# Reordered conversions and clips, and first products by 512 columns, in a gated attention and quantised FFN block

### Which function is being tuned?

```python
x = x + jnp.tanh(g_xattn[0]) * xattn(_layernorm(x), ctx, ctx, Wq, Wk, Wv)
x = x + jnp.tanh(g_ffn[0]) * ffn(_layernorm(x), clip_x, clip_down, w_gate, w_up, w_down)

def _act_fake_quant(x, clip_factor):       # one scale for the whole tensor
    scale = jax.nn.sigmoid(clip_factor) * jnp.max(jnp.abs(x)) / QMAX
    return jnp.clip(_ste_round(x / scale), -QMAX - 1.0, QMAX) * scale
def ffn(x, ...):
    xq = _act_fake_quant(x, clip_x[0])
    gate = jnp.einsum('bsh,ih->bsi', xq, _weight_fake_quant(w_gate))
    up = jnp.einsum('bsh,ih->bsi', xq, _weight_fake_quant(w_up))
    h = _act_fake_quant(jax.nn.silu(gate) * up, clip_down[0])
    return jnp.einsum('bsi,hi->bsh', h, _weight_fake_quant(w_down))
```

### What does the change do?

Behind the first inverse scale VectorE converts and clips the first 512 columns, then converts and clips the next 512; before, both conversions stood ahead of all clips. TensorE makes gate and up of the first 512 columns and then gate and up of the next 512; before, the gate of 1024 columns and then the up. GpSimd makes the small `gu_scale` first and waits for two clips before its conversion of 1024 elements a partition. The banks of two transposed batches are exchanged. Behind the second inverse scale, VectorE clips the first part of step 0 directly behind its conversion, likewise the second part; ScalarE converts 6 slots of step 1 instead of 7 and VectorE 5 instead of 4; GpSimd's conversion for step 2 waits for two clips instead of one.

```diff
@@ -46,7 +46,7 @@
 WARM_BEFORE_MAX = 2
 WARM_AT_BARRIER2 = 7
 FIRST_SLOTS = 6
-SECOND_ACT_SLOTS = 7
+SECOND_ACT_SLOTS = 6
 THIRD_ACT_SLOTS = 7
 
 
@@ -150,7 +150,7 @@
         ps = stack.enter_context(nc.psum_tensor("ps", [P, 8, CH], F32))
         U, V0, V1, SC, AT, X2, RB, WT = range(8)
         VB = (V0, V1, WT, V0, V1, WT, V0, V1)
-        TB = (U, V0, V1, SC, X2, WT, AT, RB)
+        TB = (U, V1, V0, SC, X2, WT, AT, RB)
         TURN_ORDER = (0, 1, 2, 4, 5, 3, 6, 7)
 
         def bank(n):
@@ -417,13 +417,14 @@
                                                    inverse2(b)[:, t:t + 1], -1.0, ALU.mult, ALU.mult)
                 last.then_inc(xn2_ready, 1)
 
-            pool.wait_ge(act_inv_done, 1)
-            pool.wait_ge(xn2T_ready, 2)
-            nc.gpsimd.tensor_scalar(xq_i16[:, :, 2 * CH:3 * CH], xn2T[:], act_inv[:, 0:1], 1.0, ALU.mult,
-                                    ALU.mult).then_inc(xq_int_pool, 1)
             pool.wait_ge(act_scale_done, 1)
             nc.gpsimd.tensor_scalar(gu_scale[:].rearrange("p s n -> p (s n)"), wscale[:].rearrange("p s n -> p (s n)"),
                                     act_scale[:, 0:1], 1.0, ALU.mult, ALU.mult).then_inc(gu_scale_done, 1)
+            pool.wait_ge(act_inv_done, 1)
+            pool.wait_ge(xn2T_ready, 2)
+            pool.wait_ge(xq_ready, KT)
+            nc.gpsimd.tensor_scalar(xq_i16[:, :, 2 * CH:3 * CH], xn2T[:], act_inv[:, 0:1], 1.0, ALU.mult,
+                                    ALU.mult).then_inc(xq_int_pool, 1)
 
             for i in range(FULL):
                 pool.wait_ge(silu_done[1], i + 1)
@@ -436,7 +437,7 @@
                                     ALU.mult).then_inc(out_scale_done, 1)
             pool.wait_ge(act_inv_done, 2)
             for c in (2, 3):
-                pool.wait_ge(hq_ready, c - 1)
+                pool.wait_ge(hq_ready, 2)
                 nc.gpsimd.tensor_scalar(hq_i16[c % HQ_BUFS][:, THIRD_ACT_SLOTS:, :],
                                         hid[:, THIRD_ACT_SLOTS:, c * P:(c + 1) * P], act_inv[:, 1:2], 1.0, ALU.mult,
                                         ALU.mult).then_inc(hq_int_pool, 1)
@@ -611,11 +612,16 @@
             def up_banks_read(half):
                 return hid_done[0] if half == 0 else up_out_done
 
-            def gate_input(half, c, k):
-                if half == 0:
-                    pe.wait_ge(xq_ready, KT * c + k + 1)
-                elif k == 0:
-                    pe.wait_ge(xq_ready, 2 * KT + c + 1)
+            def first_hidden():
+                for c in range(2):
+                    for g, done in enumerate((gate_done[0], up_done[0])):
+                        for k in range(KT):
+                            if g == 0:
+                                pe.wait_ge(xq_ready, KT * c + k + 1)
+                            last = nc.tensor.matmul(bank(2 * g + c), wguT[:, 0, g, k, :],
+                                                    xq[:, k, c * CH:(c + 1) * CH], start=(k == 0), stop=(k == KT - 1))
+                        if c == 1:
+                            last.then_inc(done, 1)
 
             def hidden(i, half):
                 for g, (read, done) in enumerate(((gate_banks_read(half), gate_done[half]),
@@ -624,8 +630,8 @@
                         pe.wait_ge(read, i)
                     for c in range(2):
                         for k in range(KT):
-                            if i == 0 and g == 0:
-                                gate_input(half, c, k)
+                            if i == 0 and g == 0 and k == 0:
+                                pe.wait_ge(xq_ready, 2 * KT + c + 1)
                             col = (2 * half + c) * CH
                             last = nc.tensor.matmul(bank(4 * half + 2 * g + c), wguT[:, i, g, k, :],
                                                     xq[:, k, col:col + CH], start=(k == 0), stop=(k == KT - 1))
@@ -633,9 +639,12 @@
 
             for i in range(FULL):
                 for half in range(2):
-                    if i == 0 and half == 1:
-                        pe.wait_ge(xq_int_act, 3)
-                    hidden(i, half)
+                    if i == 0 and half == 0:
+                        first_hidden()
+                    else:
+                        if i == 0:
+                            pe.wait_ge(xq_int_act, 3)
+                        hidden(i, half)
 
 
             pe.wait_ge(silu_done[0], FULL)
@@ -1062,9 +1071,8 @@
                     xq_ready, 1)
 
             dve.wait_ge(act_inv_done, 1)
-            for b in (0, 2):
-                input_ints(b)
             for c in range(2):
+                input_ints(2 * c)
                 dve.wait_ge(xq_int_dve, c + 1)
                 dve.wait_ge(xq_int_act, c + 1)
                 for k in range(KT):
@@ -1135,14 +1143,14 @@
                 last.then_inc(res_done, 1)
 
             hidden_ints(0, 3, FIRST_SLOTS)
-            hidden_ints(0, FIRST_SLOTS + 3, 2 * FULL + 1)
             dve.wait_ge(hq_int_dve, 1)
             dve.wait_ge(hq_int_act, 1)
             hidden_clip(0, 0, FIRST_SLOTS)
-            hidden_ints(1, SECOND_ACT_SLOTS, 2 * FULL + 1)
+            hidden_ints(0, FIRST_SLOTS + 3, 2 * FULL + 1)
             dve.wait_ge(hq_int_dve, 2)
             dve.wait_ge(hq_int_act, 2)
             hidden_clip(0, FIRST_SLOTS, 2 * FULL + 1)
+            hidden_ints(1, SECOND_ACT_SLOTS, 2 * FULL + 1)
             dve.wait_ge(hq_int_dve, 3)
             dve.wait_ge(hq_int_act, 3)
             hidden_clip(1, 0, 2 * FULL + 1)
```

### Where does the old version spend its time?

How to read it: one execution, slowest core, us unless ns; L and a number is a source line. 1 busy time by engine, 2 the same in 40 slices (tenths; PEclk the granted TensorE clock), 3 DMA queues, 4 the chain that set the end, 5 groups by cost and what they waited for, 6 DMA issues and landing times.

```text
span 105.0 us, 1734 instructions
## 1 busy us (share of the span) xinstructions
PE 97.6 (93%) x562; PEld 75.2 (72%) x564; DVE 80.8 (77%) x211; ACT 66.1 (63%) x125; POOL 44.0 (42%) x79
## 2 busy tenths in 40 slices
PE   5999999999999999999999996999999697899990
PEld 1368888988889888797898974444444386889970
DVE  0283388397989979887797979559999998879991
ACT  0412233647981743828817978789888989799800
POOL 7105027047082644707607595055695560350000
PEclk9999999999999999999999999999999999999999
DMA  0999999999403020403956500000000000005555
GB/s 30 379 361 287 342 414 420 432 402 404 186 2 50 0 50 0 53 7 25 175 103 125 100 0 0 0 6 3 0 0 0 0 0 0 0 6 192 208 200 200
DMA packets 10888, 13.54 MB, mean 129 GB/s; under 512 B 6400, under 2 KB 7168, under 8 KB 10880
## 3 DMA queue, kind: packets, MB, share of 16 engines
q1 hardware_dynamic: 10304, 12.66, 38.2%
q10 hardware_dynamic: 576, 0.79, 2.2%
HBM read 10.09 MB, written 2.10 MB: 116 GB/s over the span
## 4 chain that ended last, share of the span: by engine, by line
PE 56%; DVE 28%; ACT 6%; issue 4%; POOL 3%; DVEq 0%; POOLq 0%
PE ps L460 12%; DVE hmax L1086 9%; PE ps L681 9%; PE ps L480 8%; PE ps L498 8%; PE ps L450 4%; DVE shared L1081 4%; PE ps L630 2%; POOL shared L431 2%; PE ps L508 2%; DVE bn L915 2%; PE ps L510 2%; PE ps L509 2%; DVE xs L909 2%; PE ps L535 2%
## 5 line engine op out<-in xcount | busy, mean ns | idle before, releaser
L630 PE MATMUL ps<-xq,wguT 128*128 128x512 bf16 x78 | 17.2, 379 | 1.1 <-DVE xq L1061 1.0
L431 POOL TENSOR_TENSOR shared<-up_sb,silu 128x1024 f32<-128x1024 f32 x5 | 11.8, 2362 | 9.5 <-ACT up_sb L825 9.5
L630 PEld LDWEIGHTS ps<-xq,wguT 128*128 128x128 bf16 x80 | 7.8, 97 | 10.2 <-issue 1.0
L460 PE MATMUL ps<-wvT,shared 128*128 128x256 f32 x56 | 13.3, 380 | 0.0
L480 PE MATMUL ps<-shared,a_sb 128*128 128x256 f32 x56 | 13.2, 379 | 0.0
L1086 DVE TENSOR_REDUCE hmax<-shared 128x1 f32<-128x2048 f32 (+1 forms) x6 | 12.7, 2108 | 0.6
L820 ACT ACTIVATE silu<-ps,gu_scale 128x1024 f32<-128x1024 f32 x10 | 11.1, 1115 | 2.3 <-PE ps L630 2.3
L721 ACT ACTIVATE probs<-neg_scores,neg_max 128x256 f32<-128x256 f32 x8 | 4.1, 508 | 13.0 <-DVE neg_max L895 12.9
L498 PE MATMUL ps<-uT,shared 128*128 128x256 f32 (+1 forms) x64 | 11.9, 328 | 0.1
L498 PEld LDWEIGHTS ps<-uT,shared 128*128 128x128 f32 x64 | 10.7, 190 | 1.7 <-DVE uT L887 0.5
L460 PEld LDWEIGHTS ps<-wvT,shared 128*128 128x128 f32 x56 | 10.6, 190 | 1.8 <-DMA shared<-in_xc 0.4
(11 more groups left out here) (121 smaller groups left out, 190.8 us busy)
## 6 DMA issues: line engine op xcount, KB each, us to landing
shared<-in_xc SPq DMA_DIRECT2D x6, 512.0 KB, 11.0
out<-xn SPq DMA_DIRECT2D x7, 256.0 KB, 2.0
xs<-in_x SPq DMA_DIRECT2D x3, 512.0 KB, 8.9
shared<-in_wgu SPq DMA_DIRECT2D x3, 512.0 KB, 8.3
shared<-in_xc SPq DMA_DIRECT2D x4, 256.0 KB, 6.1
wd<-in_wd SPq DMA_DIRECT2D x1, 896.0 KB, 11.7
r_wide<-spread SPq DMA_DIRECT2D x4, 128.0 KB, 4.1
wq_sb<-in_wq ACTq DMA_DIRECT2D x1, 256.0 KB, 3.8
```

The lines of the kernel that those rows point to most:

```text
L431: nc.gpsimd.tensor_tensor(hid[:, 2 * i + 1, :], up_sb[i % 2][:], silu1[i % 2][:], ALU.mult).then_inc(hid_done[1], 1)
L460: last = nc.tensor.matmul(bank2(VB[b])[:, k, :], ctxT(b)[:, e, k * P:(k + 1) * P], weights[:, e, :], start=(e == 0), stop=(e == KT - 1))
L630: last = nc.tensor.matmul(bank(4 * half + 2 * g + c), wguT[:, i, g, k, :], xq[:, k, col:col + CH], start=(k == 0), stop=(k == KT - 1))
```

### How long did it take before?

| | us |
|---|---|
| median of 2 runs | 106.66 (106.61 to 106.72) |
| the profiled execution: own time | 106.76 |
| the profiled execution: span | 105.0 |
| busy: TensorE matmul | 97.6 |
| busy: VectorE | 80.8 |
| busy: ScalarE | 66.1 |
| busy: GpSimd | 44.0 |

### What was predicted before the run?

No engine alone was taken to bound the kernel where the change acts, but the wait ending last at the starts of two quantised stages. Forecast: 106.66 - 0.33 (input) - 0.07 (output) = 106.25 us as written, range 105.8 to 106.8.

### What happened to the run time?

The edit cost 0.59% of the run time.

The changed kernel takes 107.57 us (107.11 to 107.86, 15 runs); the kernel before 106.9 us (106.58 to 107.34, 14 runs) beside it. The ratio is 1.0059, 95% interval 1.0041 to 1.0076: slower by 0.6%, where 0.4% faster was forecast. The profiled span goes from 105.0 to 105.7 us. Two stretches carry it, both counted from the end of an inverse scale, which takes out what varies at the start of a profile.

The account below looks back on a forecast made before the run.

Parts of the forecast that it names:

- a gain of 0.33 us: Between the two inverse scales: the second silu was to start 0.3 to 0.35 us earlier, entered in the sum as 0.33.
- the first clips would start 0.6 us earlier: Behind the first inverse scale: first clips start near 63.36 us rather than 63.96, and TensorE earlier with them.
- the second pair of clips, two at 0.25: Input side, VectorE: these clips follow the moved conversion and end near 65.1 us, about 0.1 later than before.
- The prediction's counter-case: Input side: GpSimd stretches second vector conversion and its clips by 0.4 us or more; about 107.0 us, no separate chance.
- a gain of 0.07 us: Behind the second inverse scale: an expected gain of 0.05 to 0.1 us, entered in the sum as 0.07.
- the estimate of "0.6": Output side: VectorE's enlarged conversion of step 1 grows from 0.48 to an estimated 0.6 us.
- starts later: Output side: VectorE's conversion of step 1 begins later than before; no size given.
- The three terms of the sum: Whole kernel: 106.66 us before, less 0.33 (input side) and 0.07 (output side), written as 106.25 us.

### Why the prediction failed

**Outcome.** The kernel became 0.6% slower (ratio 1.0059, 1.0041 to 1.0076) where 106.25 us, 0.4% faster, was forecast. The traces divide the loss: 0.19 us between the two inverse scales, about 0.38 us behind the second (the issue of the last store stands 12.19 us behind it before, 12.57 after). The first is a collision: GpSimd's moved conversion stretched one VectorE clip from 0.28 to 0.76 us. The second is a conversion of VectorE, given an odd count of 128-element slots, that took 0.87 us where the even count before took 0.48. With the input half of the change alone only the first appears (27.50 us between the scales, for 27.30), with the output half alone only the second (TensorE's steady run, its products of step 1 from where it has no gaps, 3.17 us behind the second scale, for 2.79).

**Input side, forecast a gain of 0.33 us, measured a loss of 0.19.** That the first clips would start 0.6 us earlier held within 0.1: they started 1.35 us behind the scale before and 0.82 after. The step that failed is "the second pair of clips, two at 0.25". The forecast itself had GpSimd's conversion run from 63.9 to 65.05 us, over these very clips, and its sum put that overlap at nothing. The first of them took 0.76 us, because GpSimd's conversion (64.25 to 65.37 us), now released by the first clips, ran into it; the clip ended at 65.52. The first silu went from 2.93 to 3.55 us behind the scale, and the second came 0.19 later, not 0.33 earlier. With GpSimd's conversions cut to 32 elements and every wait kept, that clip took 0.30 us and the stretch fell to 27.02 us, 0.28 below the kernel before. So the rest of that sum was nearly right (a gain of 0.28, for 0.33), and the collision is nearly its whole error. Before the change GpSimd's 1.12 us lay beside VectorE's conversions out of PSUM, which it did not slow: 0.75 us each with it, and 0.75 each with GpSimd's conversion cut to 32 elements. So taking that overlap away gained nothing. The prediction's counter-case had GpSimd stretch the second conversion and its clips by 0.4 us or more; the conversion was not stretched, a clip was, by 0.47.

The Trainium skill, in "SBUF — State Buffer", section "Who interferes with whom", calls the port pair of VectorE and GpSimd an exclusive lock, which a VectorE instruction with one input takes only in its two-port modes, whose operands both lie in SBUF. By that rule moving GpSimd from a PSUM conversion onto an SBUF clip creates a collision; the trace agrees, with 0.75 us unchanged and 0.28 grown to 0.76. Either engine can be the one that waits. Behind the second scale of the kernel before, clips kept their 0.32 and 0.55 us, and GpSimd's two conversions beside them took 1.02 and 0.95 us, where one with VectorE idle took 0.70.

**Output side, forecast a gain of 0.07 us, measured a loss of 0.38.** The step that failed is the estimate of "0.6" for VectorE's conversion of step 1, which was to be worth a gain for TensorE's start of step 1. Its 640 elements took 0.87 us, and with GpSimd idle they took 0.87 too. Three and five slots of 128 took 0.61 and 0.87 us, about 1.03 ns for an element more; two, four and six took 0.35, 0.48 and 0.62, about 0.52 ns. Giving VectorE six slots made that instruction 0.26 us shorter than five. Moving one slot from ScalarE to VectorE thus changed an even count into an odd one, and the conversion filled and overran the 0.39 us for which step 1's clip had idled before. The clip started 2.19 us behind the scale before and 2.56 after. Even 0.6 us would not have given a gain: in its new place the conversion started 1.65 us behind the scale, so at 0.6 the clip could not have started before 2.25. That it "starts later" was in the prediction, but not in its sum. The slot taken from ScalarE made that engine's conversion 0.11 us shorter (1.03 to 0.92), not 0.13, and bought nothing. The row of 384 elements in 0.61 us, beside 512 in 0.48, stood in the profile before; the estimate scaled from 512 alone. (The three terms of the sum, as written, give 106.26 us and not 106.25.)

The Trainium skill, in "VectorE: DVE Perf Modes", section "Mode 2×_2P — use both read ports for one tensor", asks for an outermost dimension that is even, or odd and equal on both sides. Here the source is rows of 128 spread out in memory, the destination one run: the trace records five rows of 128 against one run of 640. It agrees, with the halved rate for odd counts.

Putting the even count back alone did not heal it: the ratio was 1.0048 (1.0028 to 1.0067). The shorter conversion let GpSimd in ahead of step 1's clip, which took 0.89 us instead of 0.58, and the steady run stayed at 3.13 us. With the even count and GpSimd released behind that clip, the steady run came at 2.76 us, in one trace. With the odd count and GpSimd's conversions cut to 32 elements it came at 3.14. So behind VectorE's new order two things make the loss, each enough by itself: the odd count, or, with an even one, the new release of GpSimd. The new order costs nothing of its own in that one trace. The price of the late release was a stall of about 0.6 us one step later.

**What stays open.** With the old order and the odd count the steady run came at 2.91 us, because the long conversion then used up the idle time ahead of step 1's clip and held up step 0's second clip instead; that kernel had its own collision one step later. A kernel with the new order, an even count and GpSimd's old release, or with its work placed in neither gap, was not tried. The exchange of two banks acts ahead of the first scale, whose end stands at 62.60 and 62.75 us in the two traces without it and at 62.59 to 63.61 with it: what it costs is not shown. The two stretches make 0.57 us, of the 0.63 us that the ratio gives. The timed ratios of single halves (1.0000 and 1.0027, each uncertain by 0.0035 to 0.004) don't part these amounts; the split rests on the traces.

### What carries over to other kernels?

Before a GpSimd instruction is moved, list what VectorE does in its new place: conversions with their source in PSUM lay beside it unharmed (0.75 us), while of an SBUF to SBUF clip and GpSimd's conversion one waited for the other (the clip 0.76 us for 0.28, or GpSimd 1.02 for 0.70). When a share is moved between engines, look for the instruction's duration by form, in every count that the profile has, since neighbouring counts can differ by a factor of two in rate; the share that balances element counts may unbalance time. An early start of the first of several inputs is worth only what the last of them allows.

### What did the runs show of the hardware?

VectorE's float32 to int16 conversion out of strided rows of 128 takes 1.03 ns for each further element from 3 to 5 rows and 0.52 ns from 2 to 4 and 6; clips of the same odd count, contiguous on both sides, are not slowed (640 elements in 0.33 us). At the lower rate the conversion also isn't disturbed: 0.87 us with GpSimd's conversion beside it and without. A clip of 1408 elements took 0.53 us with GpSimd idle and 0.88 to 0.93 behind a GpSimd conversion. A clip could start 0.14 us behind the start of a GpSimd conversion and still go first (0.32 us, GpSimd 1.02), while one that came 0.3 us behind waited (1408 elements in 0.88 us, for 0.53). Behind the start of the second of two GpSimd conversions in a row, 0.15 us was enough to wait (0.92 us). GpSimd's cost is largely fixed for small work: 12 and 32 elements took 0.28 and 0.29 us, 512 took 0.70, 1024 took 1.12.
